# Edge network on one core: one wait of Pool ahead of each eight gathers instead of one ahead of each four

## The chip, the core and the metric

The kernel runs on one core of a Trainium2 chip. The core has five engines that run their own instruction streams and meet at semaphores: TensorE (PE: matrix products into PSUM), VectorE (DVE), ScalarE (ACT: activations), GpSimd, called Pool here (POOL: it issues the indirect DMAs, the gathers) and SyncE (SP: it issues other DMAs). The metric is the time of one execution on the device, in microseconds; less is better.

## The reference

A graph of 12,500 nodes with 96 features and 400,000 edges sorted by their destination goes through two networks. The first is an edge network; the second is a two-layer graph convolution. The change touches the first alone, which comes down to this:

```python
edge_input = concat([x[src], edge_attr])                       # 96 + 32 columns
messages = gelu(edge_input @ mW1 + mb1) @ mW2 + mb2
gates = sigmoid(gelu(edge_input @ gW1 + gb1) @ gW2 + gb2)
aggregated = segment_sum(messages * gates, dst, num_nodes)
update = gelu(concat([x, aggregated]) @ uW1 + ub1) @ uW2 + ub2
h = layernorm(x + update) * ln_g + ln_b
```

The second network multiplies each edge's source row by a weight and sums by destination; the kernel does that as products with blocks of an adjacency matrix.

## The kernel before

Products that depend on a source node alone are made once per node ahead of the edge phase and stand in a table, so an edge needs one row of 192 numbers of it (96 for the message, 96 for the gate), fetched by its source index, plus the product of its attributes.

The edge phase runs 196 iterations (`ITERS`) of four quads (`QUADS_PER_ITER`); a quad is four tiles of 128 edges (`QUAD`), so there are 784 quads, in 392 pairs of an even and an odd one. The first four iterations also prepare the graph's side data; the other 192 also build blocks of the adjacency matrix (`build`), eight parts an iteration. The stages of quad s of iteration n, with the semaphore that each raises:

- Pool, `gather` (L956): four indirect DMAs bring the four tiles' rows into `hid[s]`, by the indices in `src_ids` (`s_gath[s]`, raised as the data land). There are four `hid` buffers, one for each s, so the gather of iteration n needs the rows of iteration n - 1 used up. That is the wait on `s_gated`.
- TensorE, `attr_product` (L1093): the attributes' products into PSUM (`s_attr_mm`).
- VectorE, `add` (L1656): `hid` plus that product; it waits for the gathers to land and for the product (`s_added`).
- ScalarE, `gelu` (L1339) in place in `hid` (`s_gelu`); VectorE, `dot` (L1665, L1668): the gate's inner product; ScalarE, `tanh` (L1345).
- VectorE, `gate` (L1676 to L1680): the one-hot matrix of the destinations, and the gate as a scale column (`s_gcol`).
- ScalarE, `weigh` (L1352): four ACTIVATE scale the message half of `hid[s]` into `msg` (`s_gated`). After it `hid[s]` is free.
- TensorE, the segment product (L1149): `msg` summed by destination; VectorE, `window_sum` (L1606), adds a pair's sums to the accumulator.

For the blocks, VectorE's `spread_sides` (L1700 to L1703) makes one-hot operands, TensorE's `build_part` (L1120, L1122, L1126) multiplies them into a PSUM bank (`s_built`), ScalarE's `keep_part` (L1361) copies the bank to `blocks` (`s_evac`), and SyncE's `store_blocks` (L695) writes them out.

Each engine's order is written out by hand and is the same for each quad s:

- ScalarE: weigh s, keep part 2s, tanh of quad s + 1, gelu of quad s + 2, keep part 2s + 1.
- TensorE: attribute product of quad s + 3, part 2s, segment product of quad s, part 2s + 1.
- VectorE: gate s, a window sum with every even s, `spread_sides`, dot of quad s + 1, add of quad s + 2.
- Pool: nothing but the gathers in this phase.
- SyncE, for each half of an iteration: it waits for the gathers of that half's two quads in the iteration before, loads `src_ids` (L703), waits for the attribute products, loads `attr` (L706), and stores finished blocks.

Quads past the end of an iteration are those of the next one. So the gather of quad 0 of iteration n + 1 may start once quad 0 of n is weighed, and its add comes in the step of quad 2 of n. `wait_apart` waits on a semaphore and then raises `s_passed`, for which nothing waits; it only stands between two waits.

Of the kernel before, what the change touches and what calls it, by code (L numbers as in the profile page):

```python
# [41 lines left out]
QUADS_PER_ITER = 4  # L42
# [129 lines left out]
def build(nc, io):  # L172
    ctx = contextlib.ExitStack()
    with ctx:
# [6 lines left out]
        def sem(name):  # L181
            return ctx.enter_context(nc.semaphore(name))
# [224 lines left out]
        s_gated = sem("gated")  # L407
# [149 lines left out]
        def wait_apart(eng, semaphore, value):  # L557

            eng.wait_ge(semaphore, value)
            if not isinstance(value, int):
                eng.sem_inc(s_passed, 1)
# [340 lines left out]
        def _(pool):  # L904
# [43 lines left out]
            def gather(it, n, first, last, build, ahead):  # L948
                for s in range(QUADS_PER_ITER):
                    if s % 2 == 0:  # L950
                        wait_apart(pool, s_ids[s // 2], 16 * n + 16)
                    if not first:
                        wait_apart(pool, s_gated, QUADS_PER_ITER * (n - 1) + s + 1)
                    for t in range(QUAD_SPARED[s] if first else 0, QUAD):
                        j = QUAD * (s % 2) + t
                        pool.indirect_dma_start(  # L956
                            out=hid[s][:, t, :], out_offset=None, in_=src_rows,
                            in_offset=bass.IndirectOffsetOnAxis(ap=src_ids[s // 2][:, j:j + 1], axis=0),
                        ).then_inc(s_gath[s], 16)
# [4 lines left out]

            pool.sem_inc(s_round[0], 1)
            edge_pass(pool, rounds, gather, gather_end)


# [1179 lines left out]
```

## Time and profile before

| | |
|---|---|
| runs | 10819.58, 10823.23 and 10826.32 us |
| median | 10823.23 us |
| profiled execution, its own time | 10834.52 us |
| span of its trace | 10832.5 us |
| mean granted clock of TensorE | 0.84 |
| stretch with the gathers of the edge phase | 132.6 to 5697.4 us |
| busy in the span | TensorE 8120.3, VectorE 4907.9, ScalarE 2688.3, Pool 6415.0 us |

The profile is of one execution. Its own time is 11.29 us above the median of the three runs. The rows further down come from its trace: a start, a duration in us, engine, line, operation, the tile written and the tile read; "x4" are four instructions shown as one; in brackets stands how long the engine was idle before and what ended that, where "issue" means that it waited for nothing that the profile shows and "remote" that the releaser is not known. A gather's record is that of Pool's instruction; its rows land later.

### The profile page before, as it was taken

To read this page: it belongs to the slowest core of one execution; us is meant where nothing else is said; L and a number is where in the kernel's file an instruction comes from. 1 tells how busy PE (TensorE), PEld (TensorE's weight loads), DVE (VectorE), ACT (ScalarE), POOL (GpSimd) and SP (SyncE) were. 2 spreads that over 40 slices of the span, in tenths; PEclk is the share of its full clock that TensorE was granted. 3 is DMA by queue.
4 is the path that set the end of the run, shared out by engine and by line. 5 is a ranking of instruction groups with operands and counts; after the bars stand their busy time and mean duration, and the time that the engine had idled before them with its cause. 6 is when DMAs were issued, how large, how long until landed. Compare 5 with 4: busy or idle time off the path is not lost.

```text
span 10832.5 us, 151063 instructions
## 1 busy us (share of the span) xinstructions
PE 8120.3 (75%) x42144; PEld 5212.3 (48%) x42144; DVE 4907.9 (45%) x11836; ACT 2688.3 (25%) x6600; POOL 6415.0 (59%) x6424
## 2 busy tenths in 40 slices
PE   4777777777777777777777577787777578877876
PEld 4555555555555555555555333333334333333333
DVE  6666666666666666666666122222222122222222
ACT  3444444444444444444443000000000000000000
POOL 4555555555555555555554666666664666666664
PEclk7888888888888888888886788888887688888887
DMA  4444444444444444444444466665655456666565
GB/s 147 125 140 132 139 135 136 138 133 139 132 140 132 139 135 136 139 132 140 131 139 132 161 210 215 216 221 206 222 210 197 157 207 222 217 213 219 210 219 200
DMA packets 936184, 1818.04 MB, mean 168 GB/s; under 512 B 280495, under 2 KB 748736, under 8 KB 878448
## 3 DMA queue, kind: packets, MB, share of 16 engines
q10 hardware_dynamic: 65600, 773.65, 18.8%
q1 hardware_dynamic: 618592, 578.41, 16.9%
q0 software_dynamic: 251856, 464.10, 15.3%
q8 instruction: 93, 1.52, 0.1%
q14 instruction: 43, 0.35, 0.0%
HBM read 1361.12 MB, written 454.48 MB: 168 GB/s over the span
## 4 chain that ended last, share of the span: by engine, by line
PE 57%; issue 17%; another core or an unknown queue 10%; DVE 8%; ACT 4%; DVEq 1%; DMA 1%; POOL 1%; ACTq 0%; SPq 0%; POOLq 0%
PE bd L1234 26%; PE bd L1126 6%; PE sg L1221 6%; PE pa L1093 5%; PE sg L1149 4%; PE sg L1126 3%; ACT msg L1352 3%; DVE one_hot_src L1703 2%; PE pb L1093 2%; DVE hid L1656 1%; PE bd L1120 1%; DVE prod L1665 1%; PE bd L1122 1%; DVE one_hot_dst L1702 1%
## 5 line engine op out<-in xcount | busy, mean ns | idle before, releaser
L956 POOL DMA_INDIRECT hid<-src_table,src_ids x3127 | 3124.1, 999 | 2447.7 <-ACT msg L1352 1511.6
L1234 PE MATMUL bd<-ring,table_sb 128*96 128x480 f32 x6272 | 2900.4, 610 | 398.4 <-issue 397.0
L1234 PEld LDWEIGHTS bd<-ring,table_sb 128*96 128x96 f32 x6272 | 1068.9, 175 | 1978.0 <-issue 1977.7
L1001 POOL DMA_INDIRECT hid<-conv_table,hid x1596 | 1558.2, 976 | 697.3 <-issue 488.4
L1149 PE MATMUL sg<-hot,msg 128*98 128x64 f32 x6272 | 819.3, 283 | 1243.8 <-ACT msg L1352 1241.7
L1149 PEld LDWEIGHTS sg<-hot,msg 128*98 128x98 f32 x6272 | 736.2, 197 | 1371.7 <-issue 1269.7
L1001 POOL DMA_INDIRECT feat_in<-conv_table,hid x1056 | 1024.9, 971 | 587.7 <-issue 324.9
L1126 PE MATMUL bd<-one_hot_dst,one_hot_src 128*128 128x168 bf16 (+1 forms) x10368 | 1237.4, 274 | 85.5 <-issue 83.5
L1966 DVE TENSOR_TENSOR acc<-acc,sg 96x64 f32 x400 | 87.2, 218 | 2423.6 <-remote 1431.8
L1361 ACT ACTIVATE blocks<-bd 128x480 f32<-128x480 f32 (+1 forms) x1152 | 658.3, 571 | 1982.8 <-PE bd L1126 945.7
L1126 PEld LDWEIGHTS bd<-one_hot_dst,one_hot_src 128*128 128x128 bf16 x10368 | 1007.2, 110 | 98.4 <-issue 85.1
L1703 DVE SCALAR_TENSOR_TENSOR one_hot_src<-iota_lo,side_now 128x384 bf16<-128x384 bf16 x1536 | 933.3, 608 | 0.0
L1352 ACT ACTIVATE msg<-hid,msg 128x96 f32<-128x96 f32 x3136 | 909.8, 364 | 46.2 <-DVE msg L1680 46.2
L1093 PE MATMUL pa<-w_attr,attr 128*128 128x384 f32 x1568 | 817.6, 657 | 65.2 <-DVE hid L1656 39.3
L1459 ACT ACTIVATE buf_b<-pa,mix_b_half 96x448 f32<-96x448 f32 x56 | 35.3, 630 | 2813.9 <-PE pa L1243 1709.3
L1339 ACT ACTIVATE hid<-hid 128x768 f32<-128x768 f32 x784 | 657.3, 839 | 280.8 <-DVE hid L1656 235.4
L1001 POOL DMA_INDIRECT rows_more<-conv_table,hid x528 | 525.7, 996 | 284.8 <-issue 157.4
L1606 DVE TENSOR_TENSOR acc<-acc,sg 98x64 f32 x392 | 86.9, 222 | 1304.7 <-remote 1221.2
L1093 PE MATMUL pb<-w_attr,attr 128*128 128x384 f32 x1568 | 602.0, 507 | 10.7 <-DVE hid L1656 6.0
L1944 DVE TENSOR_TENSOR conv_hot<-iota_now,hid 128x512 f32<-128x512 f32 x134 | 92.5, 690 | 958.2 <-remote 481.2
L1093 PEld LDWEIGHTS pa<-w_attr,attr 128*128 128x128 f32 x1568 | 388.6, 274 | 276.0 <-issue 151.6
L1473 ACT ACTIVATE hid<-bd,side_flag 96x480 f32<-96x480 f32 x32 | 21.0, 657 | 1875.3 <-PE bd L1234 1030.3
(248 smaller groups left out, 10329.9 us busy)
## 6 DMA issues: line engine op xcount, KB each, us to landing
ring<-adjacency ACTq DMA_DIRECT2D x448, 1680.0 KB
adjacency<-blocks SPq DMA_DIRECT2D x384, 980.0 KB
attr<-in_attr SPq DMA_DIRECT2D x392, 128.0 KB
hid<-src_table,src_ids POOLq DMA_INDIRECT x3127
hid<-conv_table,hid POOLq DMA_INDIRECT x1596
feat_in<-conv_table,hid POOLq DMA_INDIRECT x1056
conv_table<-table_sb SPq DMA_DIRECT2D x28, 336.0 KB, 2.5
feat_half<-feat_keep SPq DMA_DIRECT2D x56, 168.0 KB
```

Source lines behind the costliest of these rows:

```text
L956: pool.indirect_dma_start(out=hid[s][:, t, :], out_offset=None, in_=src_rows, in_offset=bass.IndirectOffsetOnAxis(ap=src_ids[s // 2][:, j: ...
L1001: pool.indirect_dma_start(out=conv_g[j][slot][:, t, :], out_offset=None, in_=conv_rows[l], in_offset=bass.IndirectOffsetOnAxis(ap=conv_ids ...
L1093: last = nc.tensor.matmul(attr_ps[s % 2][:, 512 * h:512 * h + 2 * H2], attr[s // 2][:, P * (s % 2):P * (s % 2 + 1)], w_attr[:, 2 * H2 * h: ...
L1120: nc.tensor.matmul(flat, y_s[q][0][:, 0, :], wide, start=True, stop=False)
L1126: op = nc.tensor.matmul(out[:, :, bass.ds(places[q][t], FAN)], y_s[q][t][:, k, :], z_s[q][t][:, z0:z0 + FAN * m].rearrange("p (b d) -> p b ...
L1149: op = nc.tensor.matmul(sums[s // 2][0:ACC_ROWS, :], msg[s % 2][:, t, :], hot[s % 2][:, t, :], start=(s % 2 == 0 and t == 0), stop=(s % 2 ...
L1221: op = nc.tensor.matmul(sg[j][0:D, WINDOW * slot:WINDOW * (slot + 1)], conv_g[j][slot][:, t, :], conv_s[j][slot][:, t, :], start=(t == 0), ...
L1234: op = nc.tensor.matmul(side_ps[w].rearrange("r (o z) -> r o z", o=UNIT_OCTETS), table_sb[:, D * k:D * (k + 1)], ring[slot][:, :, OCTET_FA ...
L1339: nc.scalar.activation(flat, flat, ACT.Gelu).then_inc(s_gelu, 1)
L1352: op = nc.scalar.activation(m[:, t, 0:D], hid[s][:, t, 0:D], ACT.Copy, scale=m[:, t, GATE_ROW:GATE_ROW + 1])
L1361: nc.scalar.activation(blocks[h][:, first:first + m, WIDTH * q:WIDTH * (q + 1)], part_bank[i % BANKS][:, 0:WIDTH * m].rearrange("p (b w) - ...
L1703: v.scalar_tensor_tensor(out=y_s[q][t][:, :, :], in0=iota_lo[:, :].unsqueeze(1).to_broadcast([P, 3, P]), scalar=side_now[:, 0, QUAD * q + ...
```

## The change

In `gather`, Pool waited ahead of each quad's four gathers until the same quad of the iteration before was weighed. After the change it waits only ahead of an even quad, and there until both that quad and the odd one behind it are weighed; the odd quad has no wait of its own. With the wait goes its counting instruction on `s_passed`. The gathers, their buffers and the orders of all the other engines are the same.

```diff
--- before.py
+++ after.py
@@ -949,8 +949,8 @@
                 for s in range(QUADS_PER_ITER):
                     if s % 2 == 0:
                         wait_apart(pool, s_ids[s // 2], 16 * n + 16)
-                    if not first:
-                        wait_apart(pool, s_gated, QUADS_PER_ITER * (n - 1) + s + 1)
+                    if not first and s % 2 == 0:
+                        wait_apart(pool, s_gated, QUADS_PER_ITER * (n - 1) + s + 2)
                     for t in range(QUAD_SPARED[s] if first else 0, QUAD):
                         j = QUAD * (s % 2) + t
                         pool.indirect_dma_start(
```

## Rows read from the trace of the kernel before

**Rows 1.** The page's costliest groups: count, busy us, mean ns, idle before, releaser
```profile
...
L956 POOL DMA_INDIRECT hid<-src_table,src_ids x3127 | 3124.1, 999 | 2447.7 <-ACT msg L1352 1511.6
...
L1339 ACT ACTIVATE hid<-hid 128x768 f32<-128x768 f32 x784 | 657.3, 839 | 280.8 <-DVE hid L1656 235.4
...
```

**Rows 2.** The gather line alone: what ended Pool's waits, who waited (us, times)
```profile
...
  issue: 903.3, 2688
...
  DVE hid L1656: 12.6, 6
...
```

**Rows 3.** Time line of ScalarE, 3009 to 3031: start, us, [idle before <-releaser]
```profile
...
3009.93 1.17 ACT L1352 ACTIVATE msg<-hid,msg 128x96 f32<-128x96 f32 x4
...
3015.59 1.16 ACT L1352 ACTIVATE msg<-hid,msg 128x96 f32<-128x96 f32 x4
...
3023.51 0.59 ACT L1361 ACTIVATE blocks<-bd 128x500 f32<-128x500 f32 x1 [2.94 <-PE bd L1126]
3024.00 1.16 ACT L1352 ACTIVATE msg<-hid,msg 128x96 f32<-128x96 f32 x4
...
```

**Rows 4.** Time line of Pool over the same pair
```profile
...
3011.91 0.95 POOL L956 DMA_INDIRECT hid<-src_table,src_ids  x1 [3.85 <-ACT msg L1352]
...
3017.56 0.95 POOL L956 DMA_INDIRECT hid<-src_table,src_ids  x1 [0.63 <-issue]
...
3021.32 0.95 POOL L956 DMA_INDIRECT hid<-src_table,src_ids  x1 [0.30 <-issue]
...
```

**Rows 5.** Time line of TensorE, 3019 to 3021
```profile
...
3019.39 0.97 PE L1126 MATMUL bd<-one_hot_dst,one_hot_src 128*128 128x175 bf16 x9
...
```

**Rows 6.** Time lines of Pool, TensorE and ScalarE, early in the block building
```profile
...
306.64 0.95 POOL L956 DMA_INDIRECT hid<-src_table,src_ids  x1 [0.30 <-issue]
307.68 0.25 PE L1126 MATMUL bd<-one_hot_dst,one_hot_src 128*128 128x168 bf16 x1 [0.47 <-issue]
...
309.14 0.57 ACT L1361 ACTIVATE blocks<-bd 128x480 f32<-128x480 f32 x1 [8.32 <-remote]
...
```

**Rows 7.** Time line of ScalarE, 699 to 745: the even weighs
```profile
...
699.75 1.16 ACT L1352 ACTIVATE msg<-hid,msg 128x96 f32<-128x96 f32 x4
...
713.83 1.16 ACT L1352 ACTIVATE msg<-hid,msg 128x96 f32<-128x96 f32 x4
...
727.84 1.16 ACT L1352 ACTIVATE msg<-hid,msg 128x96 f32<-128x96 f32 x4
...
743.32 1.17 ACT L1352 ACTIVATE msg<-hid,msg 128x96 f32<-128x96 f32 x4
...
```

**Rows 8.** Time line of Pool, 699 to 746: each burst's first and last gather
```profile
...
701.72 1.19 POOL L956 DMA_INDIRECT hid<-src_table,src_ids  x1 [3.73 <-ACT msg L1352]
...
711.06 0.95 POOL L956 DMA_INDIRECT hid<-src_table,src_ids  x1 [0.31 <-issue]
715.80 0.95 POOL L956 DMA_INDIRECT hid<-src_table,src_ids  x1 [3.80 <-ACT msg L1352]
...
724.89 0.94 POOL L956 DMA_INDIRECT hid<-src_table,src_ids  x1 [0.30 <-issue]
729.80 1.18 POOL L956 DMA_INDIRECT hid<-src_table,src_ids  x1 [3.97 <-ACT msg L1352]
...
740.38 0.95 POOL L956 DMA_INDIRECT hid<-src_table,src_ids  x1 [0.30 <-issue]
...
```

**Rows 9.** Time line of ScalarE, 466 to 497: two odd weighs
```profile
...
480.55 1.16 ACT L1352 ACTIVATE msg<-hid,msg 128x96 f32<-128x96 f32 x4
...
494.62 1.16 ACT L1352 ACTIVATE msg<-hid,msg 128x96 f32<-128x96 f32 x4
...
```

**Rows 10.** Time line of VectorE, 3026 to 3032: the two adds
```profile
...
3026.84 0.95 DVE L1656 TENSOR_TENSOR hid<-pa,hid 128x768 f32<-128x768 f32 x1
...
3030.91 0.95 DVE L1656 TENSOR_TENSOR hid<-pb,hid 128x768 f32<-128x768 f32 x1
...
```

**Rows 11.** Time line of SyncE's queue, 3020 to 3027
```profile
...
3024.18 0.33 SPq L703 DMA_DIRECT2D src_ids<-in_src  x1
...
```

## The prediction, made before the changed kernel was run

> **What bounds the kernel now.** I read the page first, then the waits of the gather line, then stretches of the time line engine by engine. The page [rows 1] gives the gather line of Pool 3,124.1 us of work and 2,447.7 us of idle time ahead of it. So Pool alone does not fill the stretch in which it gathers, and most of its idle time there, 1,511.6 us, ends with a weigh of ScalarE, the wait that the change touches. The waits of that line alone [rows 2] add that 903.3 us of idle time are put to issue, and that VectorE hardly ever waits for a gather.
>
> The pair of quads near 3,010 us shows how the loop goes. ScalarE weighs an even quad at 3009.93 for 1.17 us, to 3011.10, and the next even one at 3024.00 [rows 3]: a pair takes 14.07 us. Pool's burst begins at 3011.91, 0.81 us after that weigh, and its last gather ends at 3021.32 + 0.95 = 3022.27 [rows 4]: 10.36 us. At the boundary of the two quads Pool loses 0.63 us. The weigh of the odd quad, 3015.59 to 3016.75 [rows 3], is over 0.81 us before the second four start at 3017.56, so the second wait finds its rows ready in a normal pair. It costs its instructions, and sometimes more.
>
> So the order is: weigh of the even quad, 0.81 us, eight gathers, a pause, a copy of a block part, weigh of the next even quad. What ends that pause? TensorE's part ended by its record at 3019.39 + 0.97 = 3020.36 [rows 5], yet ScalarE copies the part only at 3023.51 [rows 3], 3.15 us later, and 1.24 us after Pool's last gather. It looks as if TensorE's results come out late while gathers run. Rows at the start of the block building [rows 6] show it plainly: ScalarE had waited 8.32 us for a part when it began at 309.14. In that stretch TensorE's instructions stood 0.72 us apart (0.25 at work, 0.47 before it for no shown reason), until the last gather ended at 306.64 + 0.95 = 307.59. 1.55 us after that the copy began.
>
> A second test is whether a longer burst makes a longer pair. Three neighbours [rows 7, 8]: bursts of 711.06 + 0.95 - 701.72 = 10.29, 724.89 + 0.94 - 715.80 = 10.03 and 740.38 + 0.95 - 729.80 = 11.53 us; the pairs around them (weigh to weigh) 14.08, 14.01 and 15.48 us. So 1.50 us more of gathers cost 1.47, but 0.26 us less of them saved only 0.07. I read this as: the burst sets the pace, and the release behind it falls on steps of about the 0.7 us just seen. The loop is a closed ring: weigh, burst, release, weigh.
>
> **The change part by part.** It takes away, 391 times or so (3,127 gathers [rows 1] in eights), the wait ahead of the second four gathers with the counting instruction behind it, and raises the first wait by one quad.
>
> *The removed wait.* The gap of 0.63 [rows 4] should become the 0.30 that stands between plain gathers. All the idle time put to issue on that line is 903.3 us over 2,688 times [rows 2]; at 0.30 each that would be 806, so at most 97 us is excess. Part of it is stalls inside a quad, which stay; I take half, 49 us. By the neighbours' rate, 0.07 per 0.26 or 27%, that is worth 13 us; the ends are 0 and 97.
>
> *The raised wait.* The burst now starts behind the odd weigh, 5.66 us later than the even one (3015.59 - 3009.93) [rows 3]. If it started later in an unchanged ring, each pair would be 5.66 us longer. But a ring may turn. With the burst starting at 3016.75 + 0.81 = 3017.56, the even weigh is no longer what the burst waits for, and the odd weigh takes its place: 0.81 + 10.03 + a release of 1.24 to 1.55 (the two seen above) + a copy and the weigh, as before. That the ring can run with the odd weigh first is to be seen early in this very trace: odd weighs at 480.55 and 494.62 [rows 9] stand 14.07 us apart, the same pace. So I put the move itself at nothing, provided that the data stay in time. For the release falling on another step I allow 0.7 us either way on up to half of the 392 pairs: 137 us either way.
>
> *What is late next.* VectorE's add of the next iteration's quad 0 starts at 3026.84 and that of quad 1 at 3030.91 [rows 10]. SyncE's load of new indices, which waits for the eight gathers to land, is issued at 3024.18 [rows 11], so landing takes no more than 3024.18 - 3022.27 = 1.91 us. The Trainium skill's "Perfetto Trace Analysis", section "Summary: the profiler window per engine type", has the record of such a transfer end with its descriptors and not with its data; the 1.91 us agree.
>
> After the change quad 0's four gathers take about 5.02 (3017.56 - 0.63 - 3011.91), so its rows are there at 3017.56 + 5.02 + 1.91 = 3024.49, 2.35 us ahead of the add. Quad 1's four take 4.71 more (3022.27 - 3017.56) behind a gap of 0.30: 3017.56 + 5.02 + 0.30 + 4.71 + 1.91 = 3029.50, 1.41 us ahead. Behind Pool's later wait only gathers are queued. On SyncE the loads of indices and attributes wait for those gathers, the stores of finished blocks stand behind these loads, and all of them come later by what the burst does, some 5.7 us. The next indices for that half of the iteration are wanted two bursts on, which covers it, so I cost all of this at nothing; were that cover gone, a pair would be longer by what is missing, up to 5.7 us.
>
> Sum: 10,834.5 (the profiled execution's own time, 2.0 us beyond its span) - 13 = 10,821.5. The median of the runs is 11.3 us under the profiled one, so 10,810 on that level.
>
> **The rivals.** *B, faster.* In the new phase the ScalarE copies that matter may no longer wait for the burst's end. Then a ring of data would set the pace: 0.81 + 5.02 + 1.91 + add 0.95 + gelu 0.84 + copy 0.59 + weigh 1.16 = 11.28 us, still above Pool's floor of 0.81 + 10.03 = 10.84. The add is that of [rows 10], the gelu the mean of its group on the page [rows 1], copy and weigh are those of [rows 3]. That is 2.79 us a pair, times 392: 1,094 us, so some 9,730; if one pair in three gets it, 10,458. For it: the part that is late today ends 3.6 us after the odd weigh's end (3020.36 - 3016.75), which would be early in the new burst. Against it: the odd-first pairs of [rows 9], which are no faster.
>
> *C, slower.* The part that the next even weigh stands behind could be caught by the burst. Today its copy is released after the burst; it would end 3020.36 - 3017.56 = 2.80 us after the first gather of the new burst. If results are already held back that early, the even weigh comes only behind the burst, and the odd weigh one step more, so the ring holds a second stage: 5.66 us more a pair, 392 times 5.66 = 2,219, so 13,040; with one pair in eight, 277, so 11,100. It decides from the point where the hold begins: under 2.80 us after the first gather it is the whole loop. For it: when the hold begins is not known; the rows only show that 8.45 us into a burst (3020.36 - 3011.91) a result was held [rows 3 to 5]. Against it: no row that I have read shows a hold in the first 3 us of a burst.
>
> *D, no change.* Gathers hold nobody up, and TensorE's lateness comes from elsewhere. Then only landing counts, it has 2.35 and 1.41 us to spare, and VectorE waited for gathers only 12.6 us in 6 times [rows 2]: 10,823. The third burst of [rows 7, 8] speaks against it: 1.50 us more of gathers, 1.47 more of the pair.
> The Trainium skill's "SBUF — State Buffer", section "Who interferes with whom", says that a DMA does not contend with a compute engine, and would give D; this trace's late copies [rows 3, 6] do not look like it. The same section lets VectorE's TENSOR_SCALAR and copies shut out Pool while it writes descriptors. Gathers of 1.19 and 1.18 us beside 0.95 [rows 8] may be that; two more long ones a pair would make 2 x 0.24 x 392 = 188 us, and the sum 10,998.
>
> **How the numbers follow.** A (the ring turns, same pace) 54%, B 14%, C 16%, D 16%. What a measurement of this kernel can tell from no change is about 0.2%, or 22 us. A's own range is 10,673 to 10,947: it is 22% of all faster by more than that, 18% within, 14% slower. D gives 10% within and 3% on either side. With B and C: faster 39%, same 28%, slower 33%. The range leaves out the fuller forms of B and C: from 10,460, B in one pair of three, to 11,110, C in one of eight.
>
> **What would show it.** Right, if after the change the burst starts 0.8 us behind the odd weigh, gaps at the quad boundary are 0.30, weigh to weigh stays near 14 us, and one copy on ScalarE still starts a little after the last gather's end. B shows as 11 to 13 us a pair with Pool's idle time gone. C shows as pairs near 19 us, with both weighs behind the burst. D shows as copies that no longer follow the gathers at an unchanged pace. The prediction falls if the adds begin to wait for gathers (more than the 12.6 us of today), or if the copy behind the burst takes two release steps instead of one.

## The result, and the profile after

The changed kernel takes 10,981.33 us (median of six runs, 10,955.24 to 10,986.38) against 10,824.77 us before: a ratio of 1.014, with a 95% interval of 1.0124 to 1.0155. The change made the kernel 1.4% slower. I had forecast 10,810, a little faster.

The page of the changed kernel: the span, and the groups of the gathers and of VectorE's adds of even quads (busy, mean ns, idle before and its releaser).

```profile
...
span 11005.4 us, 150283 instructions
...
L956 POOL DMA_INDIRECT hid<-src_table,src_ids x3127 | 3106.9, 994 | 2632.1 <-ACT msg L1352 1722.1
...
L1656 DVE TENSOR_TENSOR hid<-pa,hid 128x768 f32<-128x768 f32 x392 | 375.0, 957 | 753.3 <-DMA hid<-src_table,src_ids 598.3
...
```

The gather line alone, with what ended Pool's waits and who waited for a gather (us, times).

```profile
...
  ACT msg L1352: 1722.1, 381
  issue: 889.2, 2744
...
  DVE hid L1656: 754.5, 413
...
```

Pool's work is the same as in [rows 1], 3,106.9 us against 3,124.1; its waits for a weigh grew from 1,511.6 to 1,722.1 us. New is VectorE: it waited for gathered rows 754.5 us in 413 times, where it had been 12.6 us in 6 [rows 2]. That looks like the cause. It isn't, as the experiments show.

Two neighbouring pairs show where the time went. First Pool: the first gather, the first of the second quad, and the last of one burst, then the first and the last of the next.

```profile
...
3363.46 0.94 POOL L956 DMA_INDIRECT hid<-src_table,src_ids  x1 [5.21 <-ACT msg L1352]
...
3368.84 0.95 POOL L956 DMA_INDIRECT hid<-src_table,src_ids  x1 [0.30 <-issue]
...
3372.76 0.98 POOL L956 DMA_INDIRECT hid<-src_table,src_ids  x1 [0.30 <-issue]
3377.49 0.94 POOL L956 DMA_INDIRECT hid<-src_table,src_ids  x1 [3.74 <-ACT msg L1352]
...
3386.28 0.95 POOL L956 DMA_INDIRECT hid<-src_table,src_ids  x1 [0.30 <-issue]
```

TensorE's records over the same two pairs: the end of the even step's first part, one row for each pair.

```profile
...
3366.30 0.91 PE L1126 MATMUL bd<-one_hot_dst,one_hot_src 128*128 128x168 bf16 x9
...
3380.48 0.91 PE L1126 MATMUL bd<-one_hot_dst,one_hot_src 128*128 128x168 bf16 x9
...
```

ScalarE over the same two pairs, from odd weigh to odd weigh (L1352 weigh, L1361 copy of a part, L1339 gelu, L1345 tanh).

```profile
...
3361.49 1.17 ACT L1352 ACTIVATE msg<-hid,msg 128x96 f32<-128x96 f32 x4
...
3369.20 0.57 ACT L1361 ACTIVATE blocks<-bd 128x480 f32<-128x480 f32 x1 [2.61 <-PE sg L1126]
...
3371.33 0.84 ACT L1339 ACTIVATE hid<-hid 128x768 f32<-128x768 f32 x1 [1.38 <-issue]
3375.03 0.59 ACT L1361 ACTIVATE blocks<-sg 128x500 f32<-128x500 f32 x1 [2.86 <-remote]
3375.52 1.16 ACT L1352 ACTIVATE msg<-hid,msg 128x96 f32<-128x96 f32 x4
...
3388.84 0.57 ACT L1361 ACTIVATE blocks<-bd 128x480 f32<-128x480 f32 x1 [8.31 <-remote]
3389.30 0.29 ACT L1345 ACTIVATE buf_h<-buf_h,gate_b_half 128x4 f32<-128x4 f32 x1
3389.49 0.83 ACT L1339 ACTIVATE hid<-hid 128x768 f32<-128x768 f32 x1
3390.23 0.57 ACT L1361 ACTIVATE blocks<-bd 128x500 f32<-128x500 f32 x1
3390.69 1.16 ACT L1352 ACTIVATE msg<-hid,msg 128x96 f32<-128x96 f32 x4
...
```

The burst now starts 0.80 us behind the end of the odd weigh (3361.49 + 1.17 = 3362.66, first gather 3363.46), and the gap at the quads' boundary is 0.30 where [rows 4] had 0.63. The first pair takes 3375.52 - 3361.49 = 14.03 us, the pace of before. The second takes 3390.69 - 3375.52 = 15.17.

In both, the even step's first part ends at almost the same place of the burst: 3366.30 + 0.91 = 3367.21, 3.75 us after the first gather, and 3380.48 + 0.91 = 3381.39, 3.90 us after it. In the first pair ScalarE copies it at 3369.20, inside the burst, and so the tanh and the gelu behind it run there too; after the burst only one copy (3375.03) and the weigh are left. In the second pair the part reaches ScalarE only at 3388.84, 7.45 us after its record ended and 1.61 us after the last gather (3386.28 + 0.95 = 3387.23). Tanh, gelu and a second copy then stand between the burst and the weigh: 3390.69 - 3388.84 = 1.85 us in place of 0.49. I call such a part *caught*. ScalarE's first copy of an iteration also waits until SyncE has stored older blocks, but here it was TensorE's part that it waited for: in the trace's semaphore events `s_built` is raised at 3388.82, 0.02 us ahead of the copy.

A third kind of pair goes with Pool's long stall between two gathers. Pool, then ScalarE's weighs and the copies that it waited for:

```profile
...
3215.11 0.94 POOL L956 DMA_INDIRECT hid<-src_table,src_ids  x1 [5.37 <-ACT msg L1352]
3218.13 0.94 POOL L956 DMA_INDIRECT hid<-src_table,src_ids  x1 [2.07 <-issue]
...
3225.78 0.98 POOL L956 DMA_INDIRECT hid<-src_table,src_ids  x1 [0.30 <-issue]
3227.54 0.95 POOL L956 DMA_INDIRECT hid<-src_table,src_ids  x1 [0.78 <-ACT msg L1352]
...
3236.29 0.95 POOL L956 DMA_INDIRECT hid<-src_table,src_ids  x1 [0.30 <-issue]
...
```

```profile
...
3213.14 1.16 ACT L1352 ACTIVATE msg<-hid,msg 128x96 f32<-128x96 f32 x4
...
3218.92 0.57 ACT L1361 ACTIVATE blocks<-bd 128x480 f32<-128x480 f32 x1 [0.68 <-PE bd L1126]
...
3225.57 1.16 ACT L1352 ACTIVATE msg<-hid,msg 128x96 f32<-128x96 f32 x4
3236.64 0.57 ACT L1361 ACTIVATE blocks<-bd 128x480 f32<-128x480 f32 x1 [9.91 <-remote]
...
3240.13 1.16 ACT L1352 ACTIVATE msg<-hid,msg 128x96 f32<-128x96 f32 x4
...
3245.78 1.16 ACT L1352 ACTIVATE msg<-hid,msg 128x96 f32<-128x96 f32 x4
```

Pool stands for 2.07 us behind its first gather. The even step's first part, which ended at 3218.88 by its record, is copied at once (3218.92), and the odd weigh of 3225.57 (a pair of only 12.43 us) is over 0.03 us before the last gather ends (3226.76). So the next eight gathers follow after 0.78 us. Sixteen gathers now run from 3215.11 to 3237.24, and ScalarE waits 9.91 us for a part, now the odd step's first, until 3236.64. So the even weigh (3240.13) too stands behind the burst. That pair takes 3245.78 - 3225.57 = 20.21 us.

Sorting the times from burst to burst over the last 330 whole pairs of each trace (worked out from the start of every eighth gather) gives:

| pairs | before | after |
|---|---|---|
| under 13.76 us | 0 | 21, mean 12.90 |
| within 0.3 of 14.06 us | 306, mean 14.06 | 185, mean 14.04 |
| 14.36 to 14.96 us | 0 | 24, mean 14.51 |
| 14.96 to 16.06 us | 24, mean 15.47 | 85, mean 15.24 |
| over 16.06 us | 0 | 15, mean 19.77 |
| mean of all | 14.164 | 14.574 |

The difference, 0.41 us a pair, is 161 us over 392 pairs; the two spans differ by 172.9. Against 14.06, the pairs of 14.51 and 15.24 add 111 us in these 330, the long ones with the short ones ahead of them 86 - 25 = 61; the 34 us of stalls in the kernel before are gone into them.

### The profile page after: what moved, and what is told of

It reads as the page before. It is cut to its first block and busy times, and to the rows that moved or that the text cites. A ratio compares the mean times of both kernels' runs of the same rounds, so it can differ in the third digit from the quotient of the medians.

```text
span 11005.4 us, 150283 instructions
## 1 busy us (share of the span) xinstructions
PE 8216.9 (75%) x42144; PEld 5176.6 (47%) x42144; DVE 4960.7 (45%) x11836; ACT 2666.4 (24%) x6600; POOL 6390.7 (58%) x6424
## 5 line engine op out<-in xcount | busy, mean ns | idle before, releaser
L956 POOL DMA_INDIRECT hid<-src_table,src_ids x3127 | 3106.9, 994 | 2632.1 <-ACT msg L1352 1722.1
L1149 PE MATMUL sg<-hot,msg 128*98 128x64 f32 x6272 | 767.2, 272 | 616.3 <-ACT msg L1352 596.3
L1361 ACT ACTIVATE blocks<-bd 128x480 f32<-128x480 f32 (+1 forms) x1152 | 661.2, 574 | 2274.1 <-remote 1363.6
L1126 PEld LDWEIGHTS bd<-one_hot_dst,one_hot_src 128*128 128x128 bf16 x10368 | 1033.0, 112 | 110.1 <-issue 96.1
L1149 PEld LDWEIGHTS sg<-hot,msg 128*98 128x98 f32 x6272 | 695.1, 187 | 720.1 <-ACT msg L1352 494.4
L1352 ACT ACTIVATE msg<-hid,msg 128x96 f32<-128x96 f32 x3136 | 910.1, 364 | 46.4 <-DVE msg L1680 46.4
L1093 PEld LDWEIGHTS pa<-w_attr,attr 128*128 128x128 f32 x1568 | 332.8, 234 | 1007.4 <-issue 669.5
L1339 ACT ACTIVATE hid<-hid 128x768 f32<-128x768 f32 x784 | 656.7, 838 | 504.0 <-issue 286.7
L1656 DVE TENSOR_TENSOR hid<-pa,hid 128x768 f32<-128x768 f32 x392 | 375.0, 957 | 753.3 <-DMA hid<-src_table,src_ids 598.3
L1093 PE MATMUL pb<-w_attr,attr 128*128 128x384 f32 x1568 | 691.4, 570 | 12.9 <-issue 8.1
```

What stands on the lines that cost most here:

```text
L956: pool.indirect_dma_start(out=hid[s][:, t, :], out_offset=None, in_=src_rows, in_offset=bass.IndirectOffsetOnAxis(ap=src_ids[s // 2][:, j: ...
L1093: last = nc.tensor.matmul(attr_ps[s % 2][:, 512 * h:512 * h + 2 * H2], attr[s // 2][:, P * (s % 2):P * (s % 2 + 1)], w_attr[:, 2 * H2 * h: ...
L1126: op = nc.tensor.matmul(out[:, :, bass.ds(places[q][t], FAN)], y_s[q][t][:, k, :], z_s[q][t][:, z0:z0 + FAN * m].rearrange("p (b d) -> p b ...
L1149: op = nc.tensor.matmul(sums[s // 2][0:ACC_ROWS, :], msg[s % 2][:, t, :], hot[s % 2][:, t, :], start=(s % 2 == 0 and t == 0), stop=(s % 2 ...
L1339: nc.scalar.activation(flat, flat, ACT.Gelu).then_inc(s_gelu, 1)
L1352: op = nc.scalar.activation(m[:, t, 0:D], hid[s][:, t, 0:D], ACT.Copy, scale=m[:, t, GATE_ROW:GATE_ROW + 1])
```

## The experiments

**Theory 1**: where the burst stands is what costs. Behind the odd weigh it catches the first part of the even step in a third of the pairs, and a stall of Pool makes two bursts run together. **Theory 2**: the rows land late and the adds wait for them. **Theory 3**: taking the odd wait away costs. **Theory 4**: one wait for eight gathers costs wherever it stands. Ratios are to the kernel before on the same chip; it took 10,823 us on the chip of the first four runs, 10,960 on that of the next four, 10,942 on that of the last four.

**raised_two_waits**, the raise without the removal:

```diff
-                        wait_apart(pool, s_gated, QUADS_PER_ITER * (n - 1) + s + 1)
+                        wait_apart(pool, s_gated, QUADS_PER_ITER * (n - 1) + s + 2 - s % 2)
```

> The wait ahead of the even quad is raised as in the change, but the odd quad keeps its wait and its count. Theory 1 (the turned ring: the burst starts behind the odd weigh, and the first block part of the even step is in a third of the pairs caught by the burst, so that tanh, gelu and a second copy stand behind it) and theory 2 (the rows land late and the adds wait for them) both want the time of the changed kernel, 10,950 to 11,010 us. Theory 3 (what was taken away, the odd wait, is what costs) wants 10,800 to 10,850, the kernel before.

It took 11,042.69 us, ratio 1.0213 (1.0196 to 1.023), slower than the range given. Theory 3 falls: with the odd wait kept, the loss is all there. Its pairs fall into the same classes (185 near 14.06, 90 near 15.26, 20 near 19.8).

**raised_later**, each burst started later:

```diff
                     if not first and s % 2 == 0:
-                        wait_apart(pool, s_gated, QUADS_PER_ITER * (n - 1) + s + 2)
+                        for _ in range(3):
+                            wait_apart(pool, s_gated, QUADS_PER_ITER * (n - 1) + s + 2)
```

> The changed kernel with its wait for weighed rows made three times in a row, so that each burst starts some 0.3 to 0.7 us later. Theory 1: the first part of the even step then comes that much earlier in the burst and is caught more rarely, in under one pair in ten instead of 108 of 300; the other pairs grow by the delay itself: 10,880 to 11,080 us, the lower the smaller the delay. Theory 2: the rows land later still, every pair grows and none shrinks: 11,100 to 11,250.

It took 11,028.16 us, ratio 1.0196 (1.0179 to 1.0213), in theory 1's range and under theory 2's. The delay was small: bursts started 1.00 us behind the odd weigh in place of 0.81, and most pairs took 14.21. For so small a delay theory 1 had wanted the low end of its range, and the time is near its top. Of 330 pairs 34 were 0.3 to 2 us over that, where the changed kernel had 109; those over 16.21 rose from 15 to 22. So a burst 0.19 us later catches two thirds fewer parts, while VectorE's wait for rows grew to 868.1 us. What it won was lost to the longer usual pair (0.15 x 392 = 59 us) and to the long pairs. The traced execution, 10,993.35 us, was the fastest of the four.

**raised_copies_last**, ScalarE's order in the changed kernel:

```diff
                     weigh(n, s)
-                    if build:
-                        keep_part(2 * s, *build[1:])
...
                     if build:
+                        keep_part(2 * s, *build[1:])
                         keep_part(2 * s + 1, *build[1:])
```

> The changed kernel with ScalarE's first copy of each step moved behind that step's tanh and gelu, so that both copies stand at its end. Theory 1: a caught part no longer holds tanh and gelu behind the burst, a caught pair costs about one copy, 0.46 us, and not 1.2: 36% of 392 pairs times 0.7 to 0.8 is 100 to 115 us less: 10,850 to 10,900. Theory 2: the adds wait for the same rows: 10,950 to 11,010.

It took 10,880.21 us, ratio 1.0057 (1.004 to 1.0073), as theory 1 wanted. ScalarE over one pair of it:

```profile
...
3308.14 1.16 ACT L1352 ACTIVATE msg<-hid,msg 128x96 f32<-128x96 f32 x4
...
3319.72 0.84 ACT L1339 ACTIVATE hid<-hid 128x768 f32<-128x768 f32 x1 [3.25 <-issue]
3320.47 0.55 ACT L1361 ACTIVATE blocks<-bd 128x480 f32<-128x480 f32 x1
3321.71 0.59 ACT L1361 ACTIVATE blocks<-bd 128x500 f32<-128x500 f32 x1 [0.69 <-remote]
3322.19 1.16 ACT L1352 ACTIVATE msg<-hid,msg 128x96 f32<-128x96 f32 x4
...
```

The gelu (3319.72) comes ahead of both copies, and the pair takes 3322.19 - 3308.14 = 14.05 us. Pairs of 14.34 to 16.04 us fell to 40, with a mean of 14.6; 15 pairs over 16.04 stayed, with 62 us above the usual pair. The 20 short pairs gave 21 of that back. With the 40, some 22 us, this makes 63 us, 29 more than the 34 us of stalls in the kernel before. These 330 pairs are 32 us longer than those of the kernel before. VectorE waited for rows 891.1 us, more than in the changed kernel, in a faster run.

**weigh_first**, in the kernel before the second copy goes behind the next weigh:

```diff
                     weigh(n, s)
                     if build:
+                        if s:
+                            keep_part(2 * s - 1, *build[1:])
                         keep_part(2 * s, *build[1:])
...
-                    if build:
-                        keep_part(2 * s + 1, *build[1:])
+                if build:
+                    keep_part(2 * QUADS_PER_ITER - 1, *build[1:])
```

> The kernel before with ScalarE's second copy of each step moved behind the weigh of the next one; Pool's waits are those of before. If the prediction's ring holds (burst, late release, copy, weigh), the weigh no longer stands behind the release and a pair takes 11 to 13 us instead of 14.06: 9,650 to 10,450 us. If the weigh is held by something else than that copy, the time stays at 10,800 to 10,850.

It took 11,534.87 us, ratio 1.0662 (1.0644 to 1.068): neither. Pool, ScalarE and TensorE in one stretch of it:

```profile
...
3101.26 0.96 POOL L956 DMA_INDIRECT hid<-src_table,src_ids  x1 [3.55 <-ACT msg L1352]
...
3115.34 0.94 POOL L956 DMA_INDIRECT hid<-src_table,src_ids  x1 [0.30 <-issue]
3125.17 0.94 POOL L956 DMA_INDIRECT hid<-src_table,src_ids  x1 [8.89 <-ACT msg L1352]
...
```

```profile
...
3103.55 1.16 ACT L1352 ACTIVATE msg<-hid,msg 128x96 f32<-128x96 f32 x4
...
3107.70 1.16 ACT L1352 ACTIVATE msg<-hid,msg 128x96 f32<-128x96 f32 x4
3118.41 1.05 ACT L1361 ACTIVATE blocks<-bd 128x500 f32<-128x500 f32 x2 [9.55 <-remote]
...
3123.21 1.16 ACT L1352 ACTIVATE msg<-hid,msg 128x96 f32<-128x96 f32 x4
...
```

```profile
...
3106.42 0.97 PE L1126 MATMUL bd<-one_hot_dst,one_hot_src 128*128 128x175 bf16 x9
...
3110.55 0.25 PE L1126 MATMUL bd<-one_hot_dst,one_hot_src 128*128 128x168 bf16 x1 [0.49 <-issue]
...
3116.89 0.44 PE L1149 MATMUL sg<-hot,msg 128*98 128x64 f32 x2 [1.67 <-issue]
3117.63 0.42 PE L1149 MATMUL sg<-hot,msg 128*98 128x64 f32 x1 [0.29 <-issue]
...
```

The weigh did come free of the copy, and early: 3107.70, inside the burst. So twelve gathers ran in one go, 3101.26 to 3116.28. The part whose copy came next ended by its record at 3106.42 + 0.97 = 3107.39. ScalarE, which had been idle for 9.55 us, copied it at 3118.41, 11.02 us after that end and 2.13 us behind the last gather; the part behind it, ended at 3110.55 + 0.25 = 3110.80, was copied right after. TensorE's instructions crawled: two at 3116.89, the next at 3117.63, 0.74 us later. Beside twelve gathers in a row a result waited 11.02 us, beside eight, in the caught pair above, 7.45: that the release comes behind the burst, as in the ring of my prediction, held, and a faster weigh fed it.

**other_pairing**, one wait for eight gathers, but for an odd quad and the next even one:

```diff
-                    if not first:
-                        wait_apart(pool, s_gated, QUADS_PER_ITER * (n - 1) + s + 1)
+                    if s == 3 or (s == 1 and not first):
+                        wait_apart(pool, s_gated, QUADS_PER_ITER * n + s - 2)
```

> One wait ahead of each eight gathers, as in the change, but the eight are an odd quad and the even one behind it: Pool waits ahead of the odd quad alone, for the weigh of the next even quad. So the burst starts behind the even weigh as in the kernel before, and the odd quad's rows land two quads later. Theory 1 (where the burst stands is what costs): the pairs are those of before, 14.05 us, less the odd waits' instructions: 10,760 to 10,830 us. Theory 2 (late rows cost): VectorE's adds of odd quads wait some 2 us a pair for their rows, and the pair grows by part of it: 11,000 to 11,600. Theory 4 (one wait ahead of eight gathers costs wherever it stands): near 10,980.

It took 10,926.69 us against 10,960.02, ratio 0.9964 (0.995 to 0.9978): faster than the kernel before. The gather line's waits, and the even weighs of two pairs:

```profile
...
  ACT msg L1352: 1645.6, 386
  issue: 835.5, 2739
...
  DVE hid L1656: 805.6, 392
...
```

```profile
...
3103.16 1.17 ACT L1352 ACTIVATE msg<-hid,msg 128x96 f32<-128x96 f32 x4
...
3117.42 1.16 ACT L1352 ACTIVATE msg<-hid,msg 128x96 f32<-128x96 f32 x4
...
3131.77 1.16 ACT L1352 ACTIVATE msg<-hid,msg 128x96 f32<-128x96 f32 x4
...
```

VectorE waits for gathers 805.6 us in 392 times, more than in the changed kernel, and nothing is lost by it: a pair takes 14.26 and 14.35 us here, where the usual pair of copies_last, the kernel before but for one copy, took 14.29 on the same chip. All 330 pairs lie within 0.3 us of 14.27; not one is long. Theories 2 and 4 fall. What it won is about the stalls: in copies_last 25 of 330 pairs had 1.34 us more, 34 us; here no gap inside a burst is over 0.95 us. Why the stall isn't met there I don't know.

**raised_part_first**, in the changed kernel TensorE's first part goes ahead of the attribute product:

```diff
+                    if build:
+                        build_part(2 * s, nb, places)
                     if s + 3 < QUADS_PER_ITER:
                         attr_product(n, s + 3, True)
...
-                    if build:
-                        build_part(2 * s, nb, places)
```

> The changed kernel with TensorE's first part of each step moved ahead of that step's attribute product, which waits for an add. Theory 1: the part ends 1 to 2 us earlier against the burst and is caught rarely; what is left is the loss at Pool's longer stalls: 10,830 to 10,910 us. Theory 2: the adds still wait for the same rows: 10,950 to 11,010.

It took 11,144.81 us, ratio 1.0159 (1.014 to 1.0178): my expectation of theory 1 missed. The part did end earlier, mostly 2.4 to 5.2 us after the first gather instead of 3.8 to 7.0, but 113 of 330 pairs were still near 15.40. So it isn't simply how early in the burst a part ends that decides.

**copies_last** and **part_first**, the two orders on the kernel before (the same edits):

> The kernel before with ScalarE's first copy of each step moved behind that step's tanh and gelu. Theory 1: in the kernel before this copy is not caught by the burst, so there is nothing to win: 10,800 to 10,850 us. If that order is better for its own sake, it gains here what it gained on the changed kernel, 100 us: 10,700 to 10,750.

> The kernel before with TensorE's first part of each step moved ahead of that step's attribute product. Theory 1: nothing is caught in the kernel before, the ring through the second part stays: 10,800 to 10,850 us. If the order is better for its own sake, 10,700 to 10,770.

They took 10,960.33 us, ratio 1.0005 (0.9995 to 1.0014), and 10,936.27 us, 0.9975 (0.9966 to 0.9985). The order of the copies wins nothing in the kernel before, where no pair is of the caught kind (24 of its 330 are off the pace, all at a stall), so what it won on the changed kernel was the caught parts. The other order is 0.25% faster, less than I had allowed for.

**fewer** and **raised_fewer**, a quarter of the gathers left out (the counts that wait for them go down as well):

```diff
-                    for t in range(QUAD_SPARED[s] if first else 0, QUAD):
+                    for t in range(QUAD_SPARED[s] if first else 1, QUAD):
```

> The kernel before without the first of the four gathers of each quad from the second iteration on (a quarter of the edges' rows is left out), with the counts to match. If the burst sets the pace (burst, release, copy, weigh), a burst is two gathers or 2.5 us shorter and a pair falls from 14.05 to some 11.6 to 12.2 us: 7 to 9% under the kernel before, 9,850 to 10,100 us on a chip that runs that in 10,823. If the gathers hold up nobody (rival D of the prediction), within 0.5% of the kernel before.

> The changed kernel with the same quarter of the gathers left out. If theory 1 holds, it gains the shorter burst as well and keeps a loss against the run without the raise, of 0.5 to 2%, as parts are still caught. If the loss of the change came from rows that land late (theory 2), it falls with the shorter burst to under 0.5%, as the rows of the first quad land 1.25 us sooner.

They took 10,022.15 us, ratio 0.9172 (0.9151 to 0.9192), and 10,311.39 us, 0.9418 (0.9402 to 0.9434). The gathers set the pace, though VectorE hardly ever waits for one in the kernel before: 12.6 us in 6 times there, 3.0 us in 5 here. And the raise costs more here, 0.9418 / 0.9172 = 1.027, while VectorE's wait for rows fell to 200.3 us: theory 2 falls once more. That is above theory 1's 2% too: the pairs of both are irregular, so no run shows how much of the 2.7% is caught parts.

**raised_again** and **other_pairing_part_first**:

> The changed kernel as it is, for its ratio to the kernel before on the chip of these runs: 1.012 to 1.016 by all theories.

> One wait ahead of an odd quad and the next even one, and TensorE's first part ahead of the attribute product: the two edits that were each a little faster than the kernel before (0.9964 and 0.9975). If they take away different things, 0.992 to 0.995 of the kernel before; if both only take away the cost of Pool's long stalls or the like, 0.996 to 0.998.

The changed kernel had a ratio of 1.0222 (1.0205 to 1.0239) on this chip, above what all theories gave: 141 of its 330 pairs were near 15.39 and 23 near 19.6, where the first trace had 85 and 15. So its loss was larger on this chip, and the share of caught parts with it. The two edits together took 0.9969 (0.9959 to 0.9979), no better than the pairing alone.

## Why the prediction was wrong, point by point

- **What bounds the kernel.** The ring (weigh, burst, late release, copy, weigh) held: fewer gathers made it shorter, and twelve in a row made the release later. The time lay in my range, but on the side to which I gave 33%, and outside A's own 10,673 to 10,947. One reading was off: the long burst of [rows 8] was not "1.50 us more of gathers". Pool stood for 1.83 us behind its first gather:

```profile
...
732.82 0.94 POOL L956 DMA_INDIRECT hid<-src_table,src_ids  x1 [1.83 <-issue]
...
```

So that burst showed that a pair follows the burst's end, and not that gathers cost, for which I had used it against rival D; `fewer` shows that. And such a stall stands in each of the 24 longer pairs of the kernel before. After the change all 15 pairs over 16.06 us follow a burst with one.
- **The removed wait.** The gap is 0.30 as said. What that is worth the runs don't settle: with the odd wait kept the ratio was 1.0213, without it 1.014 and 1.0222 in other runs.
- **The raised wait: the step that failed.** I put the move itself at nothing, "provided that the data stay in time", and 0.7 us either way on half of the pairs. The ring did turn, and 185 of 330 pairs kept 14.04 us. But a turned ring puts other work beside the burst. For the sum I had asked only whether the gathered rows come in time. Which of TensorE's results would now come due inside the burst I asked in rival C alone, and of one part only. The first part of the even step came due there, and was caught in a third of the pairs. This and the run-together bursts measured +161 us, where the sum had 0. The two odd weighs of [rows 9] were true and too few to show one pair in three. Between them ScalarE's row of just this copy already shows the hold:

```profile
...
492.51 0.57 ACT L1361 ACTIVATE blocks<-bd 128x480 f32<-128x480 f32 x1 [6.97 <-remote]
...
```

It came 0.21 us behind the last gather (491.35 + 0.95 = 492.30) and 9.99 us after the first (482.52), a place at which pairs of the changed kernel still keep their pace.
- **What is late next.** I compared the new landing with the old times of the adds, 2.35 and 1.41 us ahead. But the even step itself comes sooner in the turned ring: its weigh starts 3.94 us after the odd one's start (3365.43 - 3361.49), where it had been 8.41 (3024.00 - 3015.59 [rows 3]). The adds now wait 754.5 us. I had named that as what would sink the prediction; it does no harm by itself (other_pairing, 805.6 us and faster). The other sign that I had named, a copy two steps behind the burst, did not show: it came 1.29 us behind the last gather in the usual pair (3375.03 - 3373.74), 1.61 in the caught one. SyncE's loads, which I also put at nothing, held up hardly anybody: in the changed kernel Pool waited for indices 20.8 us in 2 times and TensorE for attributes 27.3 us in 4.
- **Rival C** was the right kind, a part caught by the burst, with the wrong part, price and point. The part is the even step's first, not the one ahead of the even weigh; a caught one costs 1.2 us, as only tanh, gelu and a copy stand behind it. Its full price did come about, at Pool's stalls: there the even weigh comes only behind the burst, and 15 of 330 pairs took 19.77 - 14.06 = 5.71 us more, close to the 5.66 that I had worked out. I had not foreseen that a stall would bring it about, nor that the short pair ahead of each gives some back. (By my own sum, 10,823 + 277, the upper end of the range was 11,100, not 11,110.)
- **Rival D** falls: leaving out a quarter of the gathers made the kernel 8.3% faster. The Trainium skill's "SBUF — State Buffer", section "Who interferes with whom", has a DMA not contend with a compute engine. Here ScalarE stood idle for 9.55 us in weigh_first, waiting for a result of TensorE until 2.13 us behind the last gather, and the measurement decides. By what way gathers hold such a result up, no run here shows.
- **Rival B** didn't come: no burst ended the hold earlier, except for the most part at the stalls, where what was won (21 pairs of 12.90 us) was mostly given back in the next pair: behind 15 of them came the 15 long ones.

What stays open is what decides that one part gets out at 5.7 us and the next, ended at the same place, at 11.4. A burst 0.19 us later made it rare; a part 1 us and more earlier did not. In the changed kernel 56 of the 85 pairs near 15.24 had their even step in the first half of an iteration, in raised_again 94 of 141. So something that differs between the halves may take part; no run isolates it.

## What to carry to other kernels

Where a loop is a ring, moving a wait turns the ring; ask what each engine will then be doing beside the longest stretch, not only whether the moved work's own data come in time. A wait that grows in the new profile (here VectorE's, from 12.6 to 754.5 us) is not the cause until a run that has it too is seen to be slower. And a median pair says little: the pace was kept in most pairs, and the loss sat in a third of them.

## What the runs showed of the hardware

While Pool issues one gather behind another, what TensorE has finished can reach the other engines late: 7.45 us after the matmul's record ends in the caught pair, 11.02 us in weigh_first, with TensorE's own instructions some 0.7 us apart in the late part. Behind Pool's stall of 2.07 us a part came 0.04 us after its end (3218.88 to 3218.92). In the changed kernel the copies of the even step's first part start in steps of about 0.7 us: most of them near 5.7, 6.4, 7.1, 8.5, 10.0, 10.7 and 11.4 us after the first gather (5.74 and 11.35 in the two pairs shown). Up to 10.0 the pair is usual; near 10.7 and 11.4 stand the pairs of 14.51 and 15.24. The changed kernel's usual pair differs by chip, 14.04 against 14.22 us, and so does the share of caught parts.
